# Distance attention: where the row minima are clamped, when they are copied, and where the reciprocal lies

### What is the reference?

```python
d2 = jnp.maximum(q2[..., :, None] + k2[..., None, :] - 2.0 * qk, 1e-12)
attn = jax.nn.softmax(-jnp.sqrt(d2), axis=-1)
out = jnp.einsum('bhij,bhjd->bhid', attn, v)
out = out.transpose(0, 2, 1, 3).reshape(B, N, D)
return out @ wo.T + bo          # then gated and added to x outside
```

### Which lines change?

The clamp of the minima moves from VectorE to ScalarE as a Relu with the negative floor as bias, and the floor is added again as bias of the root. ScalarE floors the first of its two score tiles before the clamp and the second after the root, and copies the transposed minima before its first root of scores, not after it. TensorE's transpose of the minima stands after the fourth tile of second scores instead of the third. VectorE's reciprocal of the denominators is written to the PSUM bank that the output was turned from, no longer to SBUF, and the scaling reads it there; TensorE waits for the scaling, no longer for the turning, before it writes that bank again. On SyncE's queue the store of a batch's output stands behind the fourth spread of the next batch, not ahead of it.

```diff
--- before.py
+++ after.py
@@ -307,6 +307,19 @@
         dve.wait_ge(self.inverted, n + 1)
         dve.tensor_tensor(self.scaled[:, :].rearrange("p (c e) -> p c e", e=QUAD), blocks,
                           self.den_inv[:, :].unsqueeze(2).broadcast_to([P, T // QUAD, QUAD]), ALU.mult).then_inc(self.scaled_ready, 1)
+
+    def scale_in(self, dve, n, bank):
+
+        dve.wait_ge(self.out_turned, n + 2)
+        blocks = self.turned[:, :].rearrange("p (c e) -> p c e", e=QUAD)
+        den_inv = bank[:, 0:T // QUAD]
+        dve.reciprocal(den_inv, blocks[:, :, HD]).then_inc(self.inverted, 1)
+        dve.wait_ge(self.inverted, n + 1)
+        dve.tensor_tensor(self.scaled[:, :].rearrange("p (c e) -> p c e", e=QUAD), blocks,
+                          den_inv.unsqueeze(2).broadcast_to([P, T // QUAD, QUAD]), ALU.mult).then_inc(self.scaled_ready, 1)
+
+    def bank_scaled(self, pe, n):
+        wait_past(pe, self.scaled_ready, n)
 
     def turn_back(self, dve, n, g):
         dve.wait_ge(self.scaled_ready, n + 1)
@@ -3254,14 +3267,12 @@
                     sp.dma_start(token_tiles(x_out, b), xo[:, :, :]).then_inc(xo_stored, DMA)
 
                 sp.sem_inc(xo_stored, DMA)
-                for g in range(3):
+                for g in range(NG):
                     spread_least(0, g)
                 with sp.Fori(0, NB - 1) as b:
-                    spread_least(b, 3)
-                    for g in range(3):
+                    for g in range(NG):
                         spread_least(b + 1, g)
                     store(b)
-                spread_least(NB - 1, 3)
                 store(NB - 1)
                 sp.wait_ge(xo_stored, (NB + 1) * DMA)
 
@@ -3321,15 +3332,21 @@
                     if mid is not None:
                         b, g = mid
                         n = b * NG + g
-                        act.wait_ge(least_clamped, n + 1)
-                        act.activation(least[:, g % 2], least[:, g % 2], ACT.Sqrt).then_inc(least_ready, 1)
-                    if mid is not None:
-                        for u in range(ACT_UNITS):
+
+                        def floor_scores(u):
                             act.wait_ge(s_done, n * UNITS + u + 1)
-                            if u == 0:
-                                act.wait_ge(pv_done, n * TT + 1)
                             act.activation(dist[:, g % 2, 0, u * 2 * T:(u + 1) * 2 * T], ps[:, pair(u)].rearrange("p h t -> p (h t)"),
                                            ACT.Relu, bias=minus_floor[:, 0:1]).then_inc(above_floor, 1)
+
+                        act.wait_ge(pv_done, n * TT + 1)
+                        floor_scores(0)
+                        act.wait_ge(a_min, n * UNITS + UNITS + 1)
+                        act.activation(least[:, g % 2], least[:, g % 2], ACT.Relu, bias=minus_floor[:, 0:1]).then_inc(least_clamped, 1)
+                        act.wait_ge(least_clamped, n + 1)
+                        act.activation(least[:, g % 2], least[:, g % 2], ACT.Sqrt, bias=floor[:, 0:1]).then_inc(least_ready, 1)
+                        floor_scores(1)
+                        act.wait_ge(least_turned, n + 3)
+                        act.copy(least_t[:, g % 2], ps[0:GH * TT, 7, 0:P]).then_inc(least_copied, 1)
                         for kt in range(TT):
                             if kt == 0:
                                 act.wait_ge(above_floor, (n + 1) * ACT_UNITS)
@@ -3337,9 +3354,6 @@
                             else:
                                 act.wait_ge(clamped, n * DVE_UNITS + 2 * kt + 2 - ACT_UNITS + 2)
                                 act.activation(dist[:, g % 2, kt], dist[:, g % 2, kt], ACT.Sqrt).then_inc(sqrt_ready, 1)
-                            if kt == 0:
-                                act.wait_ge(least_turned, n + 3)
-                                act.copy(least_t[:, g % 2], ps[0:GH * TT, 7, 0:P]).then_inc(least_copied, 1)
                     if out is not None:
                         b, g = out
                         for kt in range(TT):
@@ -3369,8 +3383,6 @@
                             dve.wait_ge(least_turned, n + 1)
                         dve.tensor_reduce(least[:, g % 2, h * TT + 2 * j:h * TT + 2 * j + 2], ps[:, pair(UNITS + u)], op=ALU.min,
                                           axis=AX.X).then_inc(a_min, 1)
-                    dve.wait_ge(a_min, n * UNITS + UNITS + 1)
-                    dve.tensor_scalar(least[:, g % 2], least[:, g % 2], D2_MIN, None, ALU.max).then_inc(least_clamped, 1)
 
                 def add_bias(b, j):
                     dve.wait_ge(proj_done, b * 4 + 2 * j + 2)
@@ -3396,7 +3408,7 @@
                         b, g = before
                         dve.wait_ge(pv_done, (b * NG + g) * TT + 3 * TT)
                         context.turn(dve, ps[:, 6])
-                        context.scale(dve, b * NG + g)
+                        context.scale_in(dve, b * NG + g, ps[:, 6])
                     if first is not None:
                         minima(*first)
                     if before is not None:
@@ -3461,7 +3473,7 @@
                     n = b * NG + g
                     if kt == 0:
                         pe.wait_ge(v_loaded[g], (b + 1) * DMA)
-                        context.bank_free(pe, n)
+                        context.bank_scaled(pe, n)
                     pe.wait_ge(p_ready, n * TT + kt + 1)
                     for h in range(GH):
                         last = pe.matmul(ps[h * QUAD:(h + 1) * QUAD, 6], v[:, g, kt, h * QUAD:(h + 1) * QUAD],
@@ -3485,7 +3497,7 @@
                     for u in range(UNITS):
                         if mid is not None:
                             second_scores(*mid, u)
-                            if u == 2:
+                            if u == 3:
                                 turn_least(*mid)
                         if before is not None and u in (2, 3):
                             output(*before, u)
```

### Where does the old version spend its time?

One profiled execution on the slowest core, in us unless ns is written; L12 is line 12 of the kernel. 1 busy time (PEld: TensorE's weight loads), 2 busy tenths in 40 slices (PEclk: granted clock), 3 DMA queues, 4 the chain that ended last, 5 costly groups with the idle time before them and its releaser, 6 DMA issues. The chain is left out here.

```text
span 4700.7 us, 59114 instructions
## 1 busy us (share of the span) xinstructions
PE 3620.1 (77%) x16938; PEld 1859.6 (40%) x16938; DVE 3390.2 (72%) x5150; ACT 2289.5 (49%) x2703; POOL 1809.3 (38%) x1111
## 2 busy tenths in 40 slices
PE   7747777777776997876889997699968966666665
PEld 3312222222222775654534443499965511111111
DVE  6747667766776887764677775587666678888885
ACT  5745544454444223542456664122215567777775
POOL 0147767776776210002200000000043356666765
PEclk9877888878888998986889998799989967777777
DMA  3342122211221334754732331211033432223321
GB/s 112 117 183 77 52 89 109 109 65 45 107 86 36 104 107 133 175 132 130 234 84 71 71 71 48 81 45 45 27 126 108 143 102 86 93 87 92 89 86 59
DMA packets 291827, 448.77 MB, mean 95 GB/s; under 512 B 40183, under 2 KB 237432, under 8 KB 273262
## 3 DMA queue, kind: packets, MB, share of 16 engines
q1 hardware_dynamic: 241286, 389.33, 26.0%
q10 hardware_dynamic: 50408, 57.97, 4.7%
HBM read 314.06 MB, written 132.94 MB: 95 GB/s over the span
## 5 line engine op out<-in xcount | busy, mean ns | idle before, releaser
L1008 PE MATMUL mamba_psum<-mamba_hc,mamba_ident 128*128 128x512 f32 x1024 | 663.2, 771 | 355.0 <-DVE mamba_hc L916 351.7
L3280 POOL TENSOR_TENSOR distance_dist<-distance_dist,distance_least_all 128x2048 f32<-128x2048 f32 x128 | 584.6, 4597 | 290.3 <-DMA distance_least_all<-distance_least_rows 267.1
L854 POOL TENSOR_TENSOR mamba_drive<-mamba_u,mamba_b_all 128x512 f32<-128x512 f32 x512 | 635.9, 1267 | 41.0 <-DVE mamba_psum L944 26.4
L944 DVE TENSOR_TENSOR_SCAN mamba_psum<-mamba_psum,mamba_drive 128x512 f32<-128x512 f32 x344 | 408.6, 1218 | 222.4 <-ACT mamba_psum L902 189.6
L1008 PEld LDWEIGHTS mamba_psum<-mamba_hc,mamba_ident 128*128 128x128 f32 x1024 | 206.5, 231 | 785.1 <-DVE mamba_hc L916 547.2
L902 ACT ACTIVATE mamba_psum<-mamba_dt,mamba_a_neg 128x512 f32<-128x512 f32 x512 | 333.8, 682 | 294.8 <-DVE mamba_hc L916 293.8
L2319 DVE TENSOR_REDUCE causal_row_max<-causal_psum 128x1 f32<-128x512 f32 x512 | 332.7, 683 | 111.6 <-PE causal_psum L2375 101.3
L3431 PE MATMUL distance_psum<-distance_shared_k_stacks,distance_shared_q_stacks 102*128 102x512 bf16 x512 | 214.0, 514 | 172.5 <-DVE distance_least L3370 110.3
L845 POOL TENSOR_TENSOR mamba_hc<-mamba_h,mamba_c_all 128x512 f32<-128x512 f32 x168 | 212.9, 1267 | 277.5 <-DVE mamba_h L944 270.4
L3370 DVE TENSOR_REDUCE distance_least<-distance_psum 128x2 f32<-128x1024 f32 x256 | 294.6, 1214 | 20.6 <-PE distance_psum L3431 20.4
L2278 ACT ACTIVATE causal_probs<-causal_psum 128x1024 f32<-128x1024 f32 x256 | 252.3, 1022 | 116.3 <-PE causal_psum L2398 114.1
(11 more groups left out here) (454 smaller groups left out, 8602.5 us busy)
## 6 DMA issues: line engine op xcount, KB each, us to landing
mamba_b_all<-bc SPq DMA_DIRECT2D x32, 1024.0 KB, 4.6
mamba_c_all<-bc SPq DMA_DIRECT2D x32, 1024.0 KB, 9.5
distance_least_all<-distance_least_rows SPq DMA_DIRECT2D x32, 1024.0 KB, 4.6
expert_weights_w<-L_ffn_w SPq DMA_DIRECT2D x16, 1024.0 KB
z<-mamba_in_z SPq DMA_DIRECT2D x8, 1024.0 KB
xc<-mamba_in_xc SPq DMA_DIRECT2D x8, 1024.0 KB, 4.1
dt<-mamba_in_dt SPq DMA_DIRECT2D x8, 1024.0 KB, 4.3
mamba_dt<-dt SPq DMA_DIRECT2D x8, 1024.0 KB, 4.8
```

Of the source, the lines that this page charges most:

```text
L854: pool.tensor_tensor(drive[:, n % RING], u[:, m % 2], b_all[:, s], ALU.mult).then_inc(drive_ready, 1)
L944: dve.tensor_tensor_scan(out, bank, drive[:, n % RING], 0.0, ALU.mult, ALU.add).then_inc(h_ready, 1)
L1008: pe.matmul(ps[:, Y_BANK + m % 2], ident[:, :], hc[:, n % RING], start=(s == 0), stop=(s == DS - 1)).then_inc(y_summed, 1)
L3280: pool.tensor_tensor(dist[:, g % 2, kt], dist[:, g % 2, kt], least_all[:, g % 2], ALU.subtract).then_inc(shifted, 1)
```

### How long did it take before?

| what | us |
|---|---|
| median of 3 runs (4670.07 to 4691.19) | 4683.28 |
| the profiled execution's own time | 4702.8 |
| its span in the trace | 4700.7 |
| VectorE's first to last reduction of minima (256, in 32 groups) | 3772.7 to 4632.6 |
| busy in the whole span: PE, DVE, ACT, POOL | 3620.1, 3390.2, 2289.5, 1809.3 |

### What did the forecast say?

VectorE was taken to set the distance stage's pace, busy 95.4 of 110 us. Clamp 3.79 and scaling 1.95 us a group, less 1.5 given back, left 4.2 us times 32 = 134 us: 4550 us, range 4515 to 4605.

### What happened to the run time?

The kernel now needs 3.6% less time.

| | before | after |
|---|---|---|
| median of 4 runs, us | 4679.31 (4670.07 to 4691.19) | 4510.55 (4508.23 to 4514.22) |
| ratio, 95% interval | 1 | 0.9639 [0.9614, 0.9663] |
| profiled execution's own time, span, us | 4702.8, 4700.7 | 4511.93, 4510.2 |
| first to last reduction of minima, us | 3772.7 to 4632.6 | 3773.9 to 4441.7 |

The profiled execution of before was 23 us slower than its median, so the two traces show more than the medians do. By the traces all of it lies in the stretch that the change touches: that stretch begins within 1.2 us of where it did, and 68 us follow it in both.

The account below looks back on a forecast made before the run.

Parts of the forecast that it names:

- The main cause: Distance stage: GpSimd's subtraction holds VectorE's clamp of 16 columns (3.79 us on average) and scaling (2.65 us), both on the chain.
- The two terms of the forecast: VectorE, per group: clamp leaves, 3.79 us; scaling falls to about 0.7 us, saving 1.95 us; together 5.7 us, 184 us in 32.
- the term for what is given back: VectorE's new waits for TensorE, two products with v between score tiles: 1.5 us a group taken off the gain.
- the forecast gain: Distance stage: a group falls from 26.9 to about 22.7 us, 4.2 us times 32 = 134 us.
- The way to the other side: Distance stage: TensorE at its low clock throughout, 109 of 110 us, sets the pace; time stays about 4685 us; same 0.04.

### Why the prediction had the cause right and the gain too small

- **The main cause, as forecast: two VectorE instructions, the clamp of the minima and the scaling of the output, were held while GpSimd ran its subtraction, and the change takes both out of its way.** With GpSimd's tiles cut from 2048 to 16 columns in the kernel before, the clamp fell from 3.79 to 0.175 us and the scaling from 2.65 to 0.692 us without being touched, and the time by 182 us. The change itself brings the scaling to 0.687 us, with GpSimd at its full tiles, by putting one of its operands into PSUM. In the trace before, 31 of the 32 clamps are held, and each of the 31 ends within 0.1 us of the end of a GpSimd tile. The Trainium skill, "SBUF — State Buffer", section "Who interferes with whom", states this as a rule: a VectorE instruction with two SBUF inputs, or one that runs in a two-port mode such as a tensor_scalar can enter, contends with a GpSimd instruction that reads SBUF, and whoever is second is blocked for the whole of the other's instruction. The trace before agrees for both: the clamp at 4099.43 ended as GpSimd's third tile did, and the scaling at 4114.97 ended 0.5 us after GpSimd's first tile; in which mode the clamp runs no trace here shows, and some clamps of another kernel waited longer than the rule says (the last section).
- **The two terms of the forecast had the right size.** It priced the clamp at 121 us and the scaling at 62 us, by their busy time in 32 groups, and in the changed kernel the clamp and the excess of the scaling have both left VectorE, 184 us together. Alone in the kernel before, the clamp on ScalarE gained 116.0 us and the reciprocals in PSUM 68.4 us. That these come so near to the terms is partly luck: each part alone also shortened the other's hold, by 25 us of scaling in the first kernel and 20 us of clamps in the second, and some of what was freed went into other waits.
- **The step that failed is the term for what is given back.** The prediction took 1.5 us a group, 48 us, as lost to new waits for TensorE, because two products with v stand between the score tiles. Measured by the medians, 168.8 of the 184 us came through, so 15 us, 0.5 us a group, did not; the two traces lie 190.5 us apart, because the one of before ran 23 us above its median, and by them nothing was lost. The waits themselves did not grow from trace to trace: VectorE's wait for TensorE ahead of its clamps of the scores was 94.6 us in the trace before and is 90.1 us. With both parts but the order of before on ScalarE and TensorE it was 109.3 us, 15 us more than before and a third of the 48. A reading of the trace says why so little: before, TensorE's transpose of the minima stood ahead of those products and waited for the clamp, so the products were already in VectorE's waits, and with the clamp gone TensorE's whole list moved up. The products also became shorter, 705 instead of 854 ns each on average. Which of the two it was is not shown.

```profile
L3467 PE MATMUL distance_psum<-distance_dist,distance_v 128*32 128x512 f32 x1024 | 196.8, 854 | 14.2 <-ACT distance_dist L3347 13.3 <-DVE distance_out_turned L301 0.9
L3479 PE MATMUL distance_psum<-distance_dist,distance_v 128*32 128x512 f32 x1024 | 159.9, 705 | 12.3 <-ACT distance_dist L3361 10.4 <-DVE distance_out_scaled L318 1.9
```

- **The order of ScalarE's and TensorE's work, which the prediction priced at nothing, gives another 18 us.** It said of the earlier copy that it only starts GpSimd sooner, and left the floored tiles around the clamp out of the sum. With the order of before on these two engines and all else as changed, the gain was 150.7 us, 33 us short of the 184, and VectorE's idle time ahead of the clamps of the scores was 115.1 us against 95.9 us. So of the 35 us that the forecast gain fell short, about 15 are the given-back term (33 us, not 48, with the order of before) and about 18 the order. This splits the measured gain and is no test of it; which piece of the order saves the 18 us was not run apart.
- **The way to the other side did not come.** TensorE was to fall to the lower of its two clock levels, 1.2 and 2.4 GHz; the mean granted clock rose instead, from 0.72 to 0.84 of the full one in the same 110 us, with TensorE busy for 86 instead of 76 us. So VectorE's waits for it had a further reason not to grow. How much that gave was not measured apart.
- **What the forecast did not see: the parts do not have fixed prices.** Put back alone in the changed kernel, the scaling in SBUF cost 111 us and the clamp on VectorE 34 us, nearly the reverse of their gains alone. With the scaling put back, GpSimd starts just ahead of it in most groups (within 0.7 us in 22 of 32), so that the scaling is held for 3.84 us on average instead of 2.65, and in a typical step nothing hides it: the reductions behind it have their scores in PSUM already and follow without a pause. With the clamp put back, its hold, 2.83 us, falls where VectorE would soon wait for score tiles, and VectorE's idle time there shrinks from 95.9 to 33.6 us. The new order, together with the moved store, has no fixed price either: it lost 58 us with the clamp on ScalarE and the scaling in SBUF (a gain of 57.5 us against 116.0), and won 66 us with the clamp on VectorE and the reciprocals in PSUM (134.8 against 68.4).
- **The moved store** was expected to give next to nothing; it was not tried alone.

### What carries over to other kernels?

When a small VectorE instruction shows a wide spread of durations, see whether its long cases end with a GpSimd instruction. The clamp of the minima in the kernel before (minimum, median and maximum in ns):

```profile
L3373 DVE TENSOR_SCALAR distance_least<-distance_least x32: 174/3861/4452, 3782.0 to 4633.8; 128x16 f32<-128x16 f32 x32
```

If so, take it out of the way. Here an instruction with two operands was freed by putting one of them into PSUM, and one with a single operand by moving it to ScalarE. Where VectorE sets the pace, most of the excess may come through: here 151 to 169 of 184 us. Before subtracting new waits from such a gain, look in the trace before whether the work that is to cause them already waits behind the instruction that goes. And do not price the parts of a change by undoing one at a time only, nor by doing one at a time only: each part moved the other's hold, and the scaling's gain alone, 68 us, became a loss of 111 us when it alone was undone, while the clamp's 116 us became 34.

### What did the runs show of the hardware that was not expected?

A held instruction can wait past the end of the GpSimd instruction that it met: with the reciprocals in PSUM alone, one clamp of 16 columns lasted 9.83 us. GpSimd's and VectorE's timeline of that kernel (the first line is the rest of GpSimd's four tiles):

```profile
3986.73 13.43 POOL L3293 TENSOR_TENSOR distance_dist<-distance_dist,distance_least_all 128x2048 f32<-128x2048 f32 x3
```

```profile
3990.37 9.83 DVE L3386 TENSOR_SCALAR distance_least<-distance_least 128x16 f32<-128x16 f32 x1
```

Both end at 4000.2 us: GpSimd, its tiles back to back at 4.5 us each, began the next one twice while VectorE waited. With the clamp put back on VectorE in the changed kernel one took 7.69 us. And a single operand decides: the scaling with its 16 reciprocals per partition in SBUF took 3842 ns on average, with them in PSUM 687 ns, in two kernels that differ in nothing else but TensorE's wait for the bank.
